# A gated recurrence whose high-half matmuls stream their sixteen columns twice

## What was changed

Each high-half matmul of the recurrence takes its sixteen moving columns twice, by a broadcast access pattern, and writes 32 columns: the sixteen that it wrote before, and sixteen in the second half of the same accumulator tile, which nothing reads. The low-half matmuls and all others stay as they are. No instruction is added or taken away.

```diff
                     outs = [psg[g][par][:, m * P + step * BATCH:m * P + (step + 1) * BATCH] for m in range(K)]
+                    twice = psg[g][par][:].rearrange("p (a c) -> p a c", a=2)
+                    wide = [P, 2, BATCH]
                     for m in range(K):
+                        both = twice[:, :, m * P + step * BATCH:m * P + (step + 1) * BATCH]
                         for k in range(K):
                             for w in (wh, wl):
-                                pe.matmul(outs[m], w[:, 0, g, k, m * P:(m + 1) * P], high(k), start=False, stop=True,
-                                          skip_group_check=True)
+                                pe.matmul(both, w[:, 0, g, k, m * P:(m + 1) * P], high(k).unsqueeze(1).to_broadcast(wide),
+                                          start=False, stop=True, skip_group_check=True)
                     between()
```

## The program it belongs to

```python
def step(h, xs):
    xzt, xrt, xht = xs
    z = jax.nn.sigmoid(xzt + h @ U_z + vz)
    r = jax.nn.sigmoid(xrt + h @ U_r + vr)
    hh = jnp.tanh(xht + r * h @ U + vh)
    h_new = (1.0 - z) * h + z * hh
    return (h_new, h_new)
```

## The kernel as it stood

| | before |
|---|---|
| median of three runs | 1467.89 us (1465.77 to 1468.08) |
| the profiled execution's own time | 1469.01 us |
| its span | 1467.2 us |
| TensorE matmul, busy | 1326.9 us (90%) |
| TensorE weight load, busy | 974.2 us (66%) |
| VectorE, busy | 1100.1 us (75%) |
| ScalarE, busy | 550.2 us (37%) |
| mean granted TensorE clock | 0.76 |

### One profiled run, no edit

How to read it: one execution, slowest core, us unless ns; L and a number is a source line. 1 busy time by engine, 2 the same in 40 slices (tenths; PEclk the granted TensorE clock), 3 DMA queues, 4 the chain that set the end, 5 groups by cost and what they waited for, 6 DMA issues and landing times. The chain is left out here.

```text
span 1467.2 us, 45098 instructions
## 1 busy us (share of the span) xinstructions
PE 1326.9 (90%) x18961; PEld 974.2 (66%) x18961; DVE 1100.1 (75%) x4418; ACT 550.2 (37%) x1409; POOL 256.9 (18%) x194
## 2 busy tenths in 40 slices
PE   6799997098799999999999999933999999999996
PEld 3344443044688888888888888821768768768766
DVE  7667999857488888888888888885675675675672
ACT  0357747443223323233233332320444444444442
POOL 0000000056000000000000000004255455455423
PEclk9999999599755555555555555555999999999999
DMA  6000000052100000000000000033244364255213
GB/s 209 1 1 0 1 1 0 13 168 93 63 11 10 11 11 11 11 11 11 11 11 11 11 11 11 10 99 115 32 117 89 57 117 96 53 115 105 46 19 37
DMA packets 50825, 66.23 MB, mean 45 GB/s; under 512 B 9056, under 2 KB 40960, under 8 KB 50496
## 3 DMA queue, kind: packets, MB, share of 16 engines
q0 software_dynamic: 16176, 23.70, 9.9%
q1 hardware_dynamic: 32608, 37.31, 7.8%
q10 hardware_dynamic: 1840, 2.36, 0.5%
HBM read 42.90 MB, written 20.45 MB: 43 GB/s over the span
## 5 line engine op out<-in xcount | busy, mean ns | idle before, releaser
L1274 PE MATMUL ex_ps_f<-ex_xg,all_ewh_fc 128*128 128x512 f16 (+1 forms) x768 | 206.3, 346 | 0.5 <-DVE ex_xg L1347 0.5
L1219 POOL DMA_INDIRECT ex_got<-state_rows,all_gidx x80 | 87.8, 1097 | 659.7 <-POOLq L1042 635.6
L835 PE MATMUL gru_ps_g<-all_x0h,ffn_R 128*128 128x128 f16 x768 | 194.3, 273 | 4.1 <-PEq L607 4.1
L1289 PE MATMUL ex_ps_y<-all_ewh_pj,ex_Gl 128*128 128x256 f16 x640 | 174.5, 273 | 0.0
L1289 PE MATMUL ex_ps_y<-all_ewh_pj,ex_Gh 128*128 128x256 f16 x640 | 174.4, 273 | 0.0
L1289 PE MATMUL ex_ps_y<-all_ewl_pj,ex_Gh 128*128 128x256 f16 x640 | 174.4, 273 | 0.0
L1230 POOL DMA_INDIRECT out_dram<-ex_y,all_sidx x80 | 124.6, 1557 | 218.0 <-ACT ex_y L1331 215.6
L1318 ACT ACTIVATE ex_gel<-ex_ps_f,all_fcb 128x512 f32<-128x512 f32 (+1 forms) x192 | 118.0, 615 | 112.7 <-PE ex_ps_f L1274 112.7
L928 ACT ACTIVATE gru_r<-gru_ps_g 128x32 f32<-128x32 f32 x256 | 50.4, 197 | 241.1 <-PE gru_ps_g L850 241.1
L1274 PE MATMUL ex_ps_f<-ex_xg,all_ewl_fc 128*128 128x512 f16 (+1 forms) x384 | 132.7, 346 | 0.0
L1371 DVE SCALAR_TENSOR_TENSOR ex_Gl<-ex_gel,ex_Gh 128x512 f16<-128x512 f32 (+1 forms) x192 | 115.8, 603 | 6.6
(11 more groups left out here) (213 smaller groups left out, 3250.0 us busy)
## 6 DMA issues: line engine op xcount, KB each, us to landing
all_wst_fc<-in_c_fc_dram SPq DMA_DIRECT2D x8, 1024.0 KB, 6.7
all_wst_pj<-in_c_proj_dram SPq DMA_DIRECT2D x8, 1024.0 KB, 11.0
state_rows<-gru_rows SPq DMA_DIRECT2D x33, 128.0 KB, 1.7
lg_xin<-in_xT_dram SPq DMA_DIRECT2D x8, 512.0 KB, 7.4
dn_xin<-in_xT_dram SPq DMA_DIRECT2D x8, 512.0 KB, 4.1
out_dram<-dn_rows SPq DMA_DIRECT2D x8, 512.0 KB, 3.1
out_dram<-all_cst SPq DMA_DIRECT2D x20, 64.0 KB, 1.6
ex_got<-state_rows,all_gidx POOLq DMA_INDIRECT x80, 4.1
```

The lines of the kernel that those rows point to most:

```text
L835: pe.matmul(o, w, x, start=(m == 0 and j == 0), stop=True, skip_group_check=True)
L1219: pool.indirect_dma_start(out=got[p][:, t], out_offset=None, in_=table, in_offset=bass.IndirectOffsetOnAxis(ap=gidx[:, n:n + 1], axis=0))\
L1274: ins = pe.matmul(ps_f[u % RFC][:, 0:nt * P], w, x, start=(n == 0), stop=(n == 3 * K - 1))
L1289: ins = pe.matmul(ps_y[t % 2][:, 0:D], x[gb][:, k, cs], w[p][1][:, k], start=(n == 0), stop=(n == 3 * HM - 1))
```

## A guess before measuring

The prediction took each recurrence step as a loop of waits through TensorE, ScalarE and VectorE, with TensorE at half clock. Full clock would save 255 x 0.04 less about 1 us, giving 1,459 us, range 1,456 to 1,470.

## Timing with the edit

The edit saved 0.58% of the run time.

| | before | after |
|---|---|---|
| median of six runs each | 1466.62 us (1465.77 to 1468.08) | 1457.97 us (1454.99 to 1461.84) |
| ratio after / before | | 0.9942, 95% interval 0.9929 to 0.9956 |
| span of the profiled execution | 1467.2 us | 1453.1 us |
| mean granted TensorE clock | 0.76 | 0.93 |
| recurrence, first tanh to last | 387.97 to 958.52: 570.55 us | 383.13 to 945.90: 562.77 us |

The change is worth 8.65 us (0.6%), by the medians. The recurrence itself is 7.78 us shorter in the two traces; it has 255 step intervals, so a step fell from 2.237 to 2.207 us on average. The six executions after the change spread more than those before, over 6.85 us against 2.31 us, and the one that was profiled is the fastest of the six (1454.99 us).

A forecast was written before the change was run, and what follows sets the result against it.

The forecast's parts named there:

- The price of the clock, 0.04 us a step: Recurrence steps, tanh to tanh: 2.20 us at full clock, 2.24 behind it; at most 0.04 us in 255 steps, 10 us.
- That the clock would be held: TensorE in the recurrence: the added columns keep the full clock, granted 0.50 before; a little over even odds, faster 0.56.
- 32% and 41%: Recurrence step: share of TensorE column slots in use at full clock and 2.2 us a step, before and after the change.
- That the added columns are free: High-half matmuls: weight loads start every 27 ns, 32 columns at 1.2 GHz, so the second sixteen lie under the next load.
- the way to slower that the prediction named: Clock stays half; last wide matmul delays both loop groups 13 ns each, 7 us over 255 steps, 1,475 us; slower 0.14.
- full clock for nearly all steps but the last tile's: Recurrence, likeliest case: 255 x 0.04 less about 1 us saved, total 1,459 us.
- The prediction's 2,176 columns a step: Recurrence step on TensorE: 48 x 16 + 7 x 128 = 1,664 columns, plus 32 x 16 = 512 added by the change.

## Review

### Why the prediction was right

The main cause: with the change the recurrence's TensorE clock is granted at 0.90 to 0.95 instead of 0.50, and a step of the recurrence takes 2.20 us at full clock and 2.24 us at half. In the two profiled executions the recurrence fell by 7.78 us, from 570.55 to 562.77; the medians of the whole kernel fell by 8.65 us, from 1466.62 to 1457.97. The prediction was 1,459 us.

- **The price of the clock, 0.04 us a step.** The prediction read it from the few steps that the kernel before ran at full clock as the recurrence began (tanh to tanh 2.20 us, then 2.24). It held, but for its rounding: 184 of 255 intervals of the kernel after are 2.20 us, and those of the kernel before average 2.237. A doubled clock gives only 2% of a step because the step is a loop through ScalarE and VectorE, in which TensorE's part is the last four small matmuls, twice. In the kernel before, from the end of VectorE's low half of the gain to the start of the reset gate it is 0.35 us at full clock (390.92 to 391.27) and 0.37 us at half (701.95 to 702.32):

```profile
390.73 0.19 DVE L991 TENSOR_TENSOR gru_gainl<-gru_gain,gru_gainh 128x32 f16<-128x32 f32 x1
...
391.27 0.20 ACT L928 ACTIVATE gru_r<-gru_ps_g 128x32 f32<-128x32 f32 x1 [0.90 <-PE gru_ps_g L850]
...
701.76 0.19 DVE L991 TENSOR_TENSOR gru_gainl<-gru_gain,gru_gainh 128x32 f16<-128x32 f32 x1
...
702.32 0.20 ACT L928 ACTIVATE gru_r<-gru_ps_g 128x32 f32<-128x32 f32 x1 [0.92 <-PE gru_ps_g L850]
```

  The candidate has the same wait. Averaged over 35 to 45 us of steps from 700 us on, each of the two waits is 0.374 us before, at half clock, and 0.357 us after, at full; the rest, from a gate's start through VectorE to its next low half, is 0.745 us twice at either clock. The two sums are 2.24 and 2.20 us, the two steps. The difference is 17 ns for each of the two waits.
- **That the clock would be held.** This was a guess at a little over even odds, and the prediction said that none of its readings decided it; that it came true was in part luck. Its 32% and 41% are estimates: 1,664 and 2,176 columns of the 5,280 that 2.2 us hold at 2.4 columns a ns. No run shows a share at which the clock is held or lost, only what was granted in each 100 us from 400 to 900: with 1,664 and with 1,920 columns a step 0.50, with 2,176 0.90 to 0.95 as the change puts them and 0.81 to 0.87 as 48 off the loop, with 2,432 0.98 to 1.00. The runs show that the held clock, not the form of the matmuls, is what pays. With the wide matmuls only in the two groups that the loop waits for, the clock stayed at 0.50, the step at 2.24 us and the total at 1467.18 us. With the extra columns moved to the two other groups, the steps at clock 1.00 took 2.20 us with the loop's own high groups as narrow as before, apart from those right behind a fall of the clock (2.26 to 2.29 us).
- **That the added columns are free.** Right at 32 columns, at both clocks: eight weight loads take 0.27 us at full and 0.29 us at half, and with 32 columns on the loop at half clock the step stayed at 2.24 us. This also removes the way to slower that the prediction named, 13 ns for each of two groups. It holds only just: with 48 columns in the two groups off the loop eight loads took 0.37 us at half clock, such steps took 2.39 us, and that kernel was slower than before (1474.48 us).
- **How many steps keep the clock, and the rounded price: the terms that were mis-sized.** The prediction took "full clock for nearly all steps but the last tile's", 10 us less about 1 us, or 9.2 us. In the traces the recurrence gave 7.78 us. Of the 1.4 us between them, 0.65 us are the price: 570.55 us is 9.55 us above 255 x 2.20, not 10.2. The rest is the steps: the intervals after the change stand 1.8 us above 255 x 2.20, not 1, and only 0.2 us of that is the last tile. The prediction's 2,176 columns a step are those of the steps that carry seven 128-column matmuls for the next tile. A tile's first step has none of these; it has four transposes of 128 columns and six matmuls of 8 in their place. In 22 of 32 tiles the clock falls to 0.50 around there, and one of the first two intervals is 2.22 us or more. With still more columns (32 on the loop, 48 off it) the clock was 0.98 to 1.00, with the transposes in place, so the transposes alone do not bring it down; but the recurrence, 562.44 us, gained only 0.3 us.

The total came closer than its parts. The prediction's 8.9 us against the time that it knew, 1467.89 us, and the measured 8.65 us agree within 0.3 us, while the recurrence, on which it was added up, fell short by 1.4 us in the traces. That is luck: the six executions after the change differ by 6.85 us among themselves, and in six traces with the same instructions ahead of it the recurrence's first tanh starts anywhere from 383.13 to 387.97 us, so the 0.9 us between 7.78 and 8.65 has no cause that the runs show.

What stays open: why ten tiles do not fall with the change while the others do. The steps are the same in all of them but for the first and last tile, and this wasn't tested. Nor was it tested why the clock was lower, 0.81 to 0.87, when as many columns were put as 48 into the two groups off the loop.

### What to carry to other kernels

Before buying a faster TensorE clock, read its price from stretches of the same loop at both clocks: here a doubled clock is worth 2% of a step, because ScalarE and VectorE hold most of the loop (0.745 us at either clock, twice in 2.20 or 2.24 us). In this loop padding bought the clock for nothing in the matmuls whose weight loads already set the pace (one every 24 ns at full and 27 ns at half clock, where sixteen columns are 6.7 and 13 ns), up to the width that one load covered at the lower clock (32 columns in those 27 ns); past that (48 columns), a fall of the clock cost more (2.39 us for 2.24). Keep padding out of the last matmuls that another engine waits for, where sixteen columns cost 12 to 13 ns a step, and look at the granted clock of each kind of step, here a tile's first, not only at that of the usual one.

### What the runs showed of the hardware that was not expected

- The same number of added columns can raise the clock and still lose: 48 columns in two groups and 16 in the others gave clock 0.81 to 0.87 with a total of 1474.48 us, against 32 in all four high groups with 0.90 to 0.95 and 1457.97 us, and 1466.62 us with no padding at 0.50.
- Widening the two groups on the loop alone changed nothing that the runs can tell: clock 0.50, recurrence 570.46 us for 570.55. The gain is not in proportion to the columns added; it comes when the granted clock comes.
- Sixteen columns more in the four low-half matmuls that a gate waits for are visible at 2.4 GHz: 3.06 us over 255 steps, 12 ns a step for two waits (one execution of each kernel), where 16 columns at that clock work out at 6.7 ns for each wait.
